# Layer 0 of a coming chunk at half unit 8 instead of 4, the outer products at 14 instead of 12

**Profiler page.** How to read it: one execution, slowest core, us unless ns; L and a number is a source line. 1 busy time by engine, 2 the same in 40 slices (tenths; PEclk the granted TensorE clock), 3 DMA queues, 4 the chain that set the end, 5 groups by cost and what they waited for, 6 DMA issues and landing times.

```text
span 2435.7 us, 46395 instructions
## 1 busy us (share of the span) xinstructions
PE 2355.2 (97%) x11673; PEld 2055.2 (84%) x11673; DVE 1914.0 (79%) x5381; ACT 570.5 (23%) x1446; POOL 1442.0 (59%) x1041
## 2 busy tenths in 40 slices
PE   0899999999999999999999999999999999999999
PEld 0788888888888888888887888888888888888886
DVE  5567777777888777888887878878788787887884
ACT  4322232222222222223223111111111111111111
POOL 7678866888768887666657434444344443434440
PEclk9999999999999999999999999999999999999999
DMA  6433333333443334444446322221212212122110
GB/s 174 98 86 80 83 87 79 86 80 82 95 104 82 84 81 90 106 104 99 101 104 156 88 53 49 47 55 43 53 48 49 55 43 54 45 51 54 42 41 1
DMA packets 429819, 183.84 MB, mean 75 GB/s; under 512 B 148473, under 2 KB 427354, under 8 KB 429763
## 3 DMA queue, kind: packets, MB, share of 16 engines
q1 hardware_dynamic: 424771, 182.00, 32.3%
q0 software_dynamic: 4992, 1.29, 0.6%
HBM read 160.06 MB, written 23.10 MB: 75 GB/s over the span
## 4 chain that ended last, share of the span: by engine, by line
PE 91%; POOL 3%; DMA 2%; issue 2%; SPq 1%; DVE 0%; ACT 0%; DVEq 0%; ACTq 0%; POOLq 0%
PE y_ps L1208 18%; PE y_ps L1209 18%; PE y_ps L1211 18%; PE y_ps L1210 18%; PE zo_ps L1192 9%; PE zo_ps L1193 4%; PE z_ps L1182 3%; POOL area L632 2%; PE z_ps L1183 2%; PE zo_ps L1194 1%; POOL po_lo L379 0%; DMA z_turned<-z_turn 0%; POOL area L375 0%; DMA x_turned<-area 0%; DMA area<-w_dram 0%
## 5 line engine op out<-in xcount | busy, mean ns | idle before, releaser
L1038 DVE SCALAR_TENSOR_TENSOR acc<-y_ps,x,acc 128x200 f32<-128x200 f32 x4736 | 1650.0, 418 | 402.0 <-PE y_ps L1211 385.9
L1208 PE MATMUL y_ps<-w_hi,hT 128*128 128x500 f32 (+1 forms) x2048 | 800.8, 391 | 4.4 <-DMA w_st<-w_stack 2.8
L1209 PE MATMUL y_ps<-w_hi,hT 128*128 128x500 f32 (+1 forms) x2048 | 787.0, 384 | 0.0
L1211 PE MATMUL y_ps<-w_st,hT 126*128 126x500 f32 (+1 forms) x2048 | 786.2, 384 | 0.0
L1210 PE MATMUL y_ps<-w_lo,hT 128*128 128x500 f32 (+1 forms) x2048 | 784.8, 383 | 0.0
L638 POOL TENSOR_TENSOR hT<-h_raw,hT 128x128 fp32r<-128x128 f32 x127 | 58.7, 462 | 745.5 <-ACT hT L834 745.5
L1208 PEld LDWEIGHTS y_ps<-w_hi,hT 128*128 128x128 f32 x2048 | 390.0, 190 | 72.0 <-DVE acc L1038 5.7
L1211 PEld LDWEIGHTS y_ps<-w_st,hT 126*128 126x128 f32 x2048 | 385.6, 188 | 70.3
L1210 PEld LDWEIGHTS y_ps<-w_lo,hT 128*128 128x128 f32 x2048 | 385.2, 188 | 70.0
L1209 PEld LDWEIGHTS y_ps<-w_hi,hT 128*128 128x128 f32 x2048 | 390.0, 190 | 57.4
L379 POOL TENSOR_TENSOR po_lo<-area,po_hi 128x1280 fp32r<-128x1280 f32 x128 | 381.5, 2980 | 46.8 <-ACT po_hi L841 46.2
(11 more groups left out here) (116 smaller groups left out, 1425.0 us busy)
## 6 DMA issues: line engine op xcount, KB each, us to landing
area<-z_turned SPq DMA_DIRECT2D x384, 175.5 KB
area<-x_turned SPq DMA_DIRECT2D x63, 409.5 KB
z_turned<-z_turn SPq DMA_DIRECT2D x512, 28.0 KB, 1.6
h_raw<-z_turned SPq DMA_DIRECT2D x127, 64.0 KB
h_raw<-z_turned SPq DMA_DIRECT2D x381, 21.0 KB
area<-w_dram SPq DMA_DIRECT2D x38, 200.0 KB, 4.5
near_out<-x_turned SPq DMA_DIRECT2D x128, 58.5 KB
area<-z_turned SPq DMA_DIRECT2D x128, 58.5 KB
```

Of the source, the lines that this page charges most:

```text
L1038: nc.vector.scalar_tensor_tensor(out=to, in0=part, scalar=scale, in1=to if f >= 2 else zo_sb[:, u, f * O:(f + 1) * O], op0=ALU.mult, op1=A ...
L1208: nc.tensor.matmul(y, hT[:, u, 0, :], w_hi[:, cols], start=True, stop=False)
L1209: nc.tensor.matmul(y, hT[:, u, 1, :], w_hi[:, cols], start=False, stop=False)
L1211: nc.tensor.matmul(y, hT[0:RS, u, 2, :], w_st[0:RS, cols], start=False, stop=True).then_inc(y_done, 1)
```

**Timings so far.**

| what | us |
|---|---|
| median of 3 runs (2434.85 to 2436.57) | 2436.26 |
| the profiled execution's own time | 2437.44 |
| its span | 2435.7 |
| TensorE busy | 2355.2 (97%) |
| VectorE busy | 1914.0 (79%) |
| GpSimd busy | 1442.0 (59%) |
| ScalarE busy | 570.5 (23%) |

**Computes.**

```python
for W, b in ((W0, b0), (W1, b1), (W2, b2)):       # x0: [512, 39, 16], 200 outputs a layer
    z = jnp.einsum('bfd,bgd,ofg->bod', x0, h, W) + b[None, :, None]
    h = jax.nn.relu(z)
    xs.append(h)
z = jnp.sum(jnp.concatenate(xs, axis=1), axis=2)  # over the 16 numbers
h = jnp.concatenate([z, dense_ctx], axis=1)       # 616 columns
h = jnp.maximum(h @ W_top1 + b_top1, 0.0)
h = jnp.maximum(h @ W_top2 + b_top2, 0.0)
y = h @ W_top3
```

**Change tried.** In the steady steps of layer 1, `layer0(c + 3)` is issued by TensorE ahead of half unit 8 (before: 4), and `outer(c + 1)` ahead of 14 (before: 12). On VectorE, `z0_add` comes behind half 9 (before: 6) and `turn0` behind half 11 (before: 8). `turn1` stays behind half 3. Steps 0 and 1, the two closing chunks and layer 2 keep their places.

```diff
@@ VectorE, step1, between(q) @@
                     if q == 3:
                         turn1(c - 1, 1 - u)
-                    elif q == 6 and has(c + 3):
+                    elif q == 9 and has(c + 3):
                         z0_add(c + 3)
-                    elif q == 8 and has(c + 3):
+                    elif q == 11 and has(c + 3):
                         turn0(c + 3, 1 - u)
@@ TensorE, step1 @@
                         if q == 1 and has(c + 4):
                             turn_x0(c + 4, u)
-                        if q == 4 and has(c + 3):
+                        if q == 8 and has(c + 3):
                             layer0(c + 3)
-                        if q == 12:
+                        if q == 14:
                             outer(c + 1)
```

**Forecast.** TensorE sets the pace at 19.12 us a step, but in 20 early-load chunks a loop of about 22.1 us makes it wait: 2436 - 2.5 + 57 = 2490 us, range 2470 to 2501.

**After the run.** Slower: a run takes 2.0% more time than it did.

The changed kernel takes 2487.64 us (median of 4 runs, 2485.9 to 2490.31) against 2436.41 us for the kernel before in the same comparison: ratio 1.0204, 95% interval 1.0192 to 1.0217, 51 us slower. The profiled spans are 2487.6 and 2435.7 us. TensorE's busy time grew by 11.3 us (2366.5 against 2355.2 us); the rest of the difference is idle.

The account below looks back on a forecast made before the run.

Parts of the forecast that it names:

- Loop lengthened by 8 fields of 0.34 us, to about 22.1 us: Layer 1's 20 early-load chunks: 20 fields instead of 12 between turns of z1 and z0, 2.7 us more, 3.0 over TensorE's 19.12.
- 57 us for 20 early loads, less the 2.5 that the loop cost before: Two stretches of 5 and 15 early loads: first of each about 1.6 us, other 18 3.0 each; 2.5 us subtracted.
- The first load of a stretch: First early load in each of the two stretches: costs about 1.6 us, as VectorE has slack to spend.
- No movement away from the early loads: Layer 1 steps without an early load: no movement expected, since VectorE takes a field in 0.34 us and keeps up.
- The way to the other side: Early load's arrival hangs on DMA queues or another wait, loop doesn't lengthen, time stays 2436 us; chance within 0.2%: 0.07.

**Why the prediction was right, and where a step of it missed.**

**The main cause.** The kernel became 51 us slower because VectorE's turn of z0 went from behind half unit 8 to behind 11, in the 20 steps with an early load of layer 2's weights. There a loop runs through four engines: turn of z0, its store, the reads of the hidden vector that SyncE issues behind it, the early load at the end of SyncE's list, its rounding by ScalarE, z1's relu behind that on ScalarE, the turn of z1 on VectorE, and, fields later, the next turn of z0. Before, a round took 19.33 us, against the 19.12 us that TensorE needs for a step; after, it took 22.07 us on average (14 rounds from a turn of z1 at 954.92 to one at 1263.93 us). TensorE, with four y banks, waited for it: the two stretches with early loads grew by 14.1 and 42.5 us. Two runs show it from both sides. With the early load issued ahead of the store of z0, so that it no longer hangs on the turn, the changed kernel took 2432.9 us, against 2434.9 for the kernel before. With VectorE's sum and turn late and every matmul where it had been, the kernel took 2494.2 us. The sum of layer 0 moved with the turn in each run, so the two weren't parted; the turn never waited for it in the rows read.

**Loop lengthened by 8 fields of 0.34 us, to about 22.1 us.** Right in its cause, and by some luck so close in its size. Between the turns of z1 and z0 it was 7.24 us where nothing else held VectorE, as forecast (7.3). But in six of the 20 rounds it was 8.0 to 8.1, as VectorE also waited for a matmul of half 8; there the granted clock of TensorE had fallen to its lower level (0.50 from 1044.1 to 1047.3 us in one of them), behind a wait of over 2 us for VectorE. Five such rounds that can be read from turn to turn took 22.6 us on average, the other 13 took 21.9; by these numbers the clock adds an estimated 4 us to the kernel (6 x 0.7), which the forecast had not thought of. The way back from z0's turn to the next turn of z1 was 14.60 us on average (14.16 to 15.07), a little shorter than the 14.75 taken from before. The two misses cancel, and the average round is 22.07 us. With the turn behind half 9, five fields fewer stand between; the round was 20.14 us and the kernel took 2452.0.

**57 us for 20 early loads, less the 2.5 that the loop cost before.** Right in size: 14.1 + 42.5 = 56.6 us over the kernel before, where 54.5 were forecast. The first load of a stretch had been put at 1.6 us without a row behind it. In the second stretch it cost 2.2 us (the two steps from 926.70 to 967.03 us are 40.33, against 2 x 19.09), in the first 3.8 (the step from 625.97 to 648.90 us is 22.93; it holds one of the places at the lower clock). The 2.5 us are what the 16 steps from 917.08 to 1225.50 us took over 16 x 19.12 in the kernel before; with the early load moved ahead there, the kernel took 2431.3 against 2434.9 us.

**No movement away from the early loads.** This step missed. The changed kernel was 3.3 us ahead by the turn of x0 that stood at 190.25 us before, and 0.03 us a step faster in the steps that no loop holds (19.09 against 19.12). Together about 4.5 us, which is why the time came out at 2487.6 us and not near 2493 (2436.4 + 56.6). The 3.3 us were won in one step, step 2, the first with the new places: from turn of x0 to turn of x0 it took 24.23 us before (127.77 to 152.00) and 20.49 after (128.29 to 148.78). Before, TensorE had waited 1.06 us there for GpSimd's remainders ahead of layer 0 at half 4 and 1.99 us for those of the outer products ahead of half 12, and the granted clock was 0.50 from 144.9 to 147.9 us, behind the second wait. After, the first wait was gone, the second was 0.69 us, and the clock stayed at 1.00. With VectorE's order alone changed both waits stayed (0.93 and 1.99 us) but the clock didn't fall, and the kernel had been 1.7 us ahead already by the turn at 127.77, in steps whose work was the same; its turn came at 186.9 us too. So a part of the 3.3 us may differ from execution to execution.

**The way to the other side** was that the early load's arrival hangs on the queues or another wait, and so doesn't follow the turn. It did follow: early load issued 8.75 us after the turn of z0 started (1072.32 to 1081.07), rounding 4.3 us after that. The Trainium skill's page "DMA: Bandwidth & Descriptors", in "Anatomy of one DMA — SWDGE (gpsimd) path", says that DMA engines don't wait on semaphores and that such waits are served by the issuing sequencer ahead of dispatch. For SyncE's loads the trace agrees: the weight load, which needs nothing of z0, was issued 9.2 us behind the start of z0's turn before (1178.88 to 1188.11) and 8.75 us behind it after, though the turn had moved by 2.7 us against that of z1. The turn of z0 in the kernel before:

```profile
1178.88 0.41 DVE L1005 STREAM_TRANSPOSE z_turn<-z_pos 128x224 f32<-128x224 f32 x1
```

**A second cost of the new order, that was not foreseen.** With the early load issued ahead of the store of z0, the loop is gone in both orders. The new one had then been expected to win by 4 to 6 us and did not (2432.9 against 2431.3). In the two traces the new order is 3.6 us ahead at the turn of x0 where the early loads begin (626.18 against 629.75 us) and 1.6 us behind where they end (1224.11 against 1222.47): it loses 5.2 us between. In its steps with an early load VectorE's last sum of a chunk, 0.37 us alone, is held by GpSimd's 2.96 us product and takes 0.9 to 2.6 us. The steps with a sum of up to 1.5 us took 19.1 us; the longer the sum beyond that, the longer the step (1.9 us: 19.5; 2.36 us: 19.95; 2.64 us: 20.2). In the old order with the same move the sum took mostly 0.37 to 0.84 us, and every step 19.12. But that the two meet isn't enough: in the kernel before, with the load at its old place, the sum took 2.1 to 3.2 us in nearly all such steps of the second stretch, and they took 19.1 to 19.8 us. The new order bears less of a hold than the old one. A likely reason, argued from the code and not measured, is that TensorE now sends ten half units of y in a row across the sum (14 and 15, then 0 to 7) where it sent eight (12 to 15, then 0 to 3), which leaves VectorE less time to catch up.

**What to carry to other kernels.**

Before moving work that is "off the critical path" follow what hangs behind it on every in-order engine, the queue that issues DMAs included, around to the same place in the next step, and compare the length of that round with the step of the busiest engine. A loop at 19.3 us beside a step of 19.1 has no slack: each field put into it is paid in full, once a round. And an independent load belongs ahead of the waits in its queue that it doesn't need, not at the end: moved ahead of the store of z0 it made the loop vanish (2487.6 to 2432.9 us), and the place of the turn then hardly mattered.

**What the runs showed of the hardware.**

VectorE's sum of two SBUF operands into SBUF (128x200, 0.37 us alone) lasted until GpSimd's two-input product ended when that was running. In the kernel after:

```profile
966.99 2.95 POOL L375 TENSOR_TENSOR area<-area,near_out 128x1280 f32<-128x1280 f32 x1
```

```profile
967.20 2.96 DVE L1048 TENSOR_TENSOR z_sum<-acc 128x200 f32<-128x200 f32 x1
970.09 0.75 DVE L1038 SCALAR_TENSOR_TENSOR acc<-y_ps,x,zo_sb 128x200 f32<-128x200 f32 x2
```

It started 0.21 us behind the product and ended at 970.16, 0.22 us after it (969.94): held for the whole of it, not slowed in proportion. The profile counts the hold as VectorE's busy time, not as a wait. VectorE's fields, which read y from PSUM, ran at 0.34 us each beside GpSimd's work (15 in 5.05 us from 1065.41, of which GpSimd was busy from 1066.99 on). The Trainium skill says so in "SBUF — State Buffer", section "SBUF: two separate sides": an operation of VectorE with two SBUF inputs and one of GpSimd that reads SBUF contend for one pair of ports, held by whichever came first for its whole instruction. The rows above agree.

TensorE's granted clock fell to its lower level six times in the two stretches of the changed kernel, each time behind a wait of 2.05 to 2.68 us, and was at full again a few us later, with TensorE busy all the while. It did not fall behind every such wait: ahead of 1110.30 us TensorE had stood 2.94 us, and the matmuls behind it ran at full clock. With VectorE's order alone changed it fell ten times, nine of them behind waits of 2.40 to 2.66 us and one behind 1.83. In the kernels whose waits there were 1.43 us and shorter it did not fall.
